# Two cross-attention and feed-forward layers on one core: the second feed-forward product turned round

### What is the reference?

```python
x = x + L0_xattn(layernorm(x), ctx, ctx, mask, ...)
x = x + L0_ffn(layernorm(x), ...)   # relu; a router keeps 4 of 16 blocks of hidden features per token
x = x + L1_xattn(layernorm(x), ctx, ctx, ...)
x = x + L1_ffn(layernorm(x), ...)
# both feed-forward blocks end in
y = jnp.einsum('bsh,he->bse', h, w2) + b2   # h: 8 x 512 x 1024, w2: 1024 x 256
```

### What does the change do?

The second product now keeps a 128x128 piece of `w2` stationary and moves all 512 tokens of the hidden chunk, so that its sums stand with features on the partitions, one PSUM bank for each half of the features (`dh`). After a batch's last chunk ScalarE copies both banks to `ysb` (the memory of `xnT`), TensorE turns them back with eight transposes in two halves into ring banks, VectorE adds each half to x, and in the end each half has its own store.

```diff
-                for tt in range(TB):
+                for dh in range(KT):
                     if r >= B:
                         u = first_slot(r, c) + 1
                     else:
-                        while len(placed.get(u, ())) >= (0 if u % 32 in F_SLOTS else 1 if u % 2 == 0 else 2):
+                        while len(placed.get(u, ())) >= (0 if u % 32 in F_SLOTS else 1):
                             u += 1
...
+    def z_at(t, s):
+
+        for half_ in range(2):
+            r = Y_DONE.get(8 * t + s - 2 - half_)
+            if r is not None:
+                return r, half_
+        return None
...
-            def second_product(r, c, tt):
+            def second_product(r, c, dh):
+
                 n = NC * r + c
-                if tt == 0:
+                if dh == 0:
                     pe.wait_ge(hlo, n + 1)
-                    if c == 0 and r > 0:
-                        pe.wait_ge(yout, 2 * r)
...
-                for m, (a, b) in enumerate(((0, 0), (0, 1), (1, 0))):
-                    last = pe.matmul(ps_y[:, tt // 2, tt % 2, :], hT[:, c % 2, a, tt * P:(tt + 1) * P], w2[:, b, c, :],
-                                     start=(c == 0 and m == 0 and tt % 2 == 0), stop=(c == NC - 1 and m == 2 and tt % 2 == 1),
-                                     skip_group_check=True)
-                if tt == TB - 1:
+                if c == 0 and r > 0:
+                    pe.wait_ge(yev, 2 * r - 1 + dh)
+                for m, (a, b) in enumerate(((0, 0), (1, 0), (0, 1))):
+                    last = pe.matmul(ps_y[:, dh, :], w2[:, b, c, dh * P:(dh + 1) * P], hT[:, c % 2, a, :],
+                                     start=(c == 0 and m == 0), stop=(c == NC - 1 and m == 2))
+                if dh == KT - 1:
                     last.then_inc(yp, 1)
+
+            def turn_back(r, half_):
+
+                pe.wait_ge(yev, 2 * (r + 1))
+                bank = bank_of(("z", r, half_))
+                for tt in range(2):
+                    at = slice((2 * half_ + tt) * P, (2 * half_ + tt + 1) * P)
+                    for dh in range(KT):
+                        last = pe.transpose(bank[:, (tt * KT + dh) * P:(tt * KT + dh + 1) * P], ysb[:, dh, at], ident_sb[:, :])
+                last.then_inc(qfilled, 1)
...
+            def sums(r):
+
+                act.wait_ge(yp, NC * (r + 1))
+                act.wait_ge(kfilled, KF["p", min(r + TB, RUNS - 1), 1, 0] + 1)
+                if r > 0:
+                    act.wait_ge(qfilled, QF["z", r - 1, 1] + 1)
+                for dh in range(KT):
+                    act.copy(ysb[:, dh, :], ps_y[:, dh, :]).then_inc(yev, 1)
...
                     u = 8 * t + s - 1
+                    if u in Y_DONE:
+                        sums(Y_DONE[u])
...
-            def add_y(r):
-                dve.wait_ge(yp, NC * (r + 1))
-                dve.wait_ge(xb2, r + 1)
-                for k in range(2):
-                    xi = x_sb[:, rows_of(r) + 2 * k:rows_of(r) + 2 * k + 2, :]
-                    dve.tensor_tensor(xi, ps_y[:, k], xi, ALU.add).then_inc(yout, 1)
+            def add_y(r, half_):
+                dve.wait_ge(qfilled, QF["z", r, half_] + 1)
+                if half_ == 0:
+                    dve.wait_ge(xb2, r + 1)
+                xi = x_sb[:, rows_of(r) + 2 * half_:rows_of(r) + 2 * half_ + 2, :]
+                dve.tensor_tensor(xi, ps[:, BANK["z", r, half_], :].rearrange("p (t d) -> p t d", t=2), xi, ALU.add).then_inc(qdrained, 1)
```

More of the change, by code:

```diff
@@ L124, in place_second @@
                     else:
-                        while len(placed.get(u, ())) >= (0 if u % 32 in F_SLOTS else 1 if u % 2 == 0 else 2):
+                        while len(placed.get(u, ())) >= (0 if u % 32 in F_SLOTS else 1):
                             u += 1
-                    placed.setdefault(u, []).append((r, c, tt))
+                    placed.setdefault(u, []).append((r, c, dh))
                     done = u
@@ L131, in merged @@
     S_AT = place_second()
-    Y_DONE = {u: x[0] for u, xs in S_AT.items() for x in xs if x[1:] == (NC - 1, TB - 1)}
+    Y_DONE = {u: x[0] for u, xs in S_AT.items() for x in xs if x[1:] == (NC - 1, KT - 1)}
+    def z_at(t, s):
[4 more added lines that the diff above has]
+        return None
     def narrow(t):
@@ L167, in slot_turns @@
             yield ("t", r), "dve", 0
+        if z_at(t, s) is not None:
+            yield ("z", *z_at(t, s)), "dve", 0
         if r is not None and r < B and s == 7:
@@ L295, in merged @@
         ps_o = ctx.enter_context(nc.psum_tensor("ps_o", [P, S], F32))
-        ps_y = ps[:, RING:RING_WIDE, :].rearrange("p r (t d) -> p r t d", t=2)
+        ps_y = ps[:, RING:RING_WIDE, :]
+        ysb = xnT
         wqk_in, wv_in, wo_in, bqk_in = sem("wqk_in"), sem("wv_in"), sem("wo_in"), sem("bqk_in")
@@ L313, in merged @@
         lgc, top, abs8, mrk, pnd = sem("lgc"), sem("top"), sem("abs8"), sem("mrk"), sem("pnd")
-        yp, yout, stored = sem("yp"), sem("yout"), sem("stored")
+        yp, yev, stored = sem("yp"), sem("yev"), sem("stored")
         G_IDENT, G_ONES, G_ROWS, G_ALL, V_SETUP = 5, 7, 9, 13, 9
@@ L410, in normal_in, with store @@
                 sp.dma_start(num[:, :], oscr[at:at + 2].rearrange("g (j r) c -> (g j) r c", r=32)[:, 0:DH, :]).then_inc(nld, 16)
-            def store(r):
-                sp.wait_ge(yout, 2 * (r + 1))
-                sp.dma_start(outt[:, rows_of(r):rows_of(r) + TB, :], x_sb[:, rows_of(r):rows_of(r) + TB, :]).then_inc(stored, 16)
+            def store(r, half_):
+                rows = slice(rows_of(r) + 2 * half_, rows_of(r) + 2 * half_ + 2)
+                sp.wait_ge(qdrained, QD["z", r, half_] + 1)
+                sp.dma_start(outt[:, rows, :], x_sb[:, rows, :]).then_inc(stored, 16)
             load_x(0)
@@ L480, in _ @@
                     if r is not None and r >= B:
-                        store(r)
-            sp.wait_ge(stored, 16 * B)
+                        store(r, 0)
+                        store(r, 1)
+            sp.wait_ge(stored, 32 * B)
         @block.tensor
@@ L495, in bank_of @@
                 if key == Y_BACK:
-                    pe.wait_ge(yout, 2 * B)
+                    pe.wait_ge(yev, 2 * B)
                 if BEFORE[key] is not None:
@@ L655, in step @@
                     lead = 1 if t < TAIL else 0
-                    for r, c, tt in seconds[:lead]:
-                        second_product(r, c, tt)
+                    for r, c, dh in seconds[:lead]:
+                        second_product(r, c, dh)
                     g = group_at(t, MR_LAG)
@@ L683, in step @@
                         turn_penalties(r)
+                    if z_at(t, s) is not None:
+                        turn_back(*z_at(t, s))
                     if 8 * t + s in F_AT:
                         first_product(*F_AT[8 * t + s])
-                    for r, c, tt in seconds[lead:]:
-                        second_product(r, c, tt)
+                    for r, c, dh in seconds[lead:]:
+                        second_product(r, c, dh)
                     if pv_at(t, s) is not None:
@@ L732, in turned_x @@
                     act.wait_ge(kfilled, KF["p", r - 1, 1, 0] + 1)
+                if r > TB and half_ == 0:
+                    act.wait_ge(qfilled, QF["z", min(r - TB, B) - 1, 1] + 1)
                 act.copy(xnT[:, :, 2 * half_ * P:(2 * half_ + 2) * P].rearrange("p k (t c) -> p t k c", t=2),
@@ L866, in statistics @@
                     else:
-                        dve.wait_ge(yout, 2 * (r - B + 1))
+                        dve.wait_ge(qdrained, QD["z", r - B, 1] + 1)
                     need(dve, mvd, TB * i, i)
@@ L948, in _ @@
                         route(r, s - 3)
+                    if z_at(t, s) is not None:
+                        add_y(*z_at(t, s))
                     if 8 * t + s - 1 in F_AT and F_AT[8 * t + s - 1][0] >= B:
                         hidden_low(*F_AT[8 * t + s - 1])
-                    if 8 * t + s - 1 in Y_DONE:
-                        add_y(Y_DONE[8 * t + s - 1])
                     r = at_step(t, STATS)
```

### Where does the old version spend its time?

The page is one execution under the profiler, slowest core; times in us unless marked ns, Lnnn a source line. Parts: engine busy times, 40 slices in busy tenths (PEclk is TensorE's granted clock), DMA queues, the critical chain, the costliest instruction groups (busy, mean ns, idle before and its releaser), DMA issues. The chain is left out here.

```text
span 1388.3 us, 22400 instructions
## 1 busy us (share of the span) xinstructions
PE 1296.0 (93%) x7670; PEld 625.3 (45%) x7670; DVE 846.7 (61%) x1601; ACT 787.5 (57%) x1490; POOL 592.6 (43%) x707
## 2 busy tenths in 40 slices
PE   3799999999999999999999999999999999999998
PEld 1322335444454544445444444323233233888887
DVE  3887866465565655655565565678778784344442
ACT  1277675555545555555555555576767778444443
POOL 6454453635436454454534543334433203543440
PEclk8699999999999999999999999999999999999999
DMA  5454542322413224232141321435435331000000
GB/s 153 95 130 134 136 121 62 88 48 84 101 55 89 44 74 102 64 89 50 63 100 47 90 59 53 100 105 146 125 89 123 107 83 56 26 30 16 31 16 31
DMA packets 107251, 111.62 MB, mean 80 GB/s; under 512 B 19840, under 2 KB 86144, under 8 KB 107136
## 3 DMA queue, kind: packets, MB, share of 16 engines
q1 hardware_dynamic: 95872, 93.11, 26.9%
q10 hardware_dynamic: 11264, 17.05, 3.6%
HBM read 63.21 MB, written 46.66 MB: 79 GB/s over the span
## 5 line engine op out<-in xcount | busy, mean ns | idle before, releaser
L841 DVE TENSOR_REDUCE nmax<-ps 128x1 bf16<-128x512 f32 x1024 | 652.7, 687 | 388.0 <-PE ps L508 386.4
L721 ACT ACTIVATE probs<-ps 128x512 f32<-128x512 f32 x1024 | 551.5, 597 | 430.6 <-PE ps L523 428.9
L537 PE MATMUL ps_o<-probs,v_sb 128*32 128x512 f32 x2048 | 272.9, 604 | 10.1 <-ACT oraw L754 6.4
L640 PE MATMUL ps<-w,hT 128*128 128x256 f32 x1536 | 244.7, 293 | 15.1 <-DVE x_sb L894 6.7
L640 PEld LDWEIGHTS ps<-w,hT 128*128 128x128 f32 x1536 | 201.3, 188 | 94.0 <-issue 71.7
L508 PE MATMUL ps<-stack 48*128 48x512 f16 x1024 | 216.6, 384 | 21.7 <-DMA stack<-img 16.4
L622 PE MATMUL ps<-xnTf,w 128*128 128x512 f32 x768 | 207.9, 406 | 4.5 <-ACT probs L721 3.4
L523 PE MATMUL ps<-stack 49*128 49x512 f16 x1024 | 203.5, 386 | 4.6 <-ACT probs L721 3.8
L523 PEld LDWEIGHTS ps<-stack 49*128 49x128 f16 x1024 | 49.8, 93 | 315.7 <-issue 168.4
L622 PEld LDWEIGHTS ps<-xnTf,w 128*128 128x128 f32 x768 | 134.7, 188 | 50.8 <-issue 17.7
L773 ACT ACTIVATE h<-ps,b 128x512 f32<-128x512 f32 x128 | 88.3, 690 | 97.3 <-PE ps L622 77.0
(11 more groups left out here) (81 smaller groups left out, 1074.5 us busy)
## 6 DMA issues: line engine op xcount, KB each, us to landing
img<-qhl SPq DMA_DIRECT2D x192, 128.0 KB
stack<-img SPq DMA_DIRECT2D x64, 384.0 KB, 5.9
oscr<-oraw ACTq DMA_DIRECT2D x64, 256.0 KB, 3.9
cT<-in_ctx SPq DMA_DIRECT2D x16, 512.0 KB, 3.7
rbc<-rscr SPq DMA_DIRECT2D x32, 256.0 KB
num<-oscr SPq DMA_DIRECT2D x32, 256.0 KB
x_sb<-in_x SPq DMA_DIRECT2D x8, 512.0 KB, 4.7
wraw<-in_L_ffn_w SPq DMA_DIRECT2D x32, 128.0 KB, 3.6
```

The costliest lines, as they stand in the source:

```text
L537: last = pe.matmul(ps_o[32 * j:32 * (j + 1), :], v_sb[:, r % 2, kt * H + (g % TB) * G + j, :], probs[:, n % 3, j, :], start=(kt == 0), sto ...
L640: last = pe.matmul(ps_y[:, tt // 2, tt % 2, :], hT[:, c % 2, a, tt * P:(tt + 1) * P], w2[:, b, c, :], start=(c == 0 and m == 0 and tt % 2 ...
L721: act.activation(probs[:, e % 3, j, :], ps[:, BANK["e", g, kt, j], :], ACT.Exp, scale=1.0 / DH**0.5).then_inc(kdrained, 1)
L841: dve.tensor_reduce(nmax[:, g % 2, c:c + 1], ps[:, BANK["s", g, qt, pair, a], :], AX_X, ALU.max).then_inc(qdrained, 1)
```

### How fast was the old version?

| what | value |
|---|---|
| median of three runs | 1390.28 us (1389.57 to 1391.27) |
| the profiled execution: its own time | 1390.4 us |
| span of its trace | 1388.3 us |
| TensorE busy, share of the span | 1296.0 us, 93% |
| VectorE, ScalarE, GpSimd busy | 61%, 57%, 43% |
| mean granted TensorE clock | 0.988 |
| a ScalarE copy of one PSUM bank (L754), mean | 582 ns |
| gelu or relu of a hidden chunk (L773), its cast in layer 1 (L778), mean | 690 ns, 621 ns |
| the low half on VectorE in the tail (L886), most often | 0.69 us |
| addition of `ps_y` to x (L894), mean of one of two | 681 ns |

### Faster or slower?

| | before | after |
|---|---|---|
| median | 1390.42 us (4 runs) | 1418.79 us (4 runs, 1417.93 to 1419.81) |
| profiled execution: its own time, span | 1390.4 us, 1388.3 us | 1419.81 us, 1417.7 us |
| last attention sums copied out (start of the copy) | 1184.2 us | 1174.9 us |
| from there to the end: the tail | 204.1 us | 242.8 us |

What follows compares the result with a forecast made beforehand. TensorE, busy 93% of the span, was taken to bound the kernel. Layer 0 gains 30 less 9, 21 us; the tail loses 15 us; 6 us net gives 1384 us, 8 times in 10 between 1372 and 1395.

Steps and rivals of the forecast that it cites:

- layer 0's feed-forward work: Layer 0, between attention work: 30 us from wider second-product passes less 9 us for transposes, 21 us gained.
- layer 1's tail: Layer 1's tail: wider passes worth nothing, transposes, border stalls and a later end together lose 15 us.
- the stall at a batch border: Seven batch borders of the tail: TensorE stalls 1.9 us, about 1 us more each than today, 7 us.
- The chain: Tail border: two ScalarE copies, then gelu, cast and low half, 3.3 us from last sum to next second product.
- TensorE's clock: Whole kernel: TensorE taken at the full granted clock in the stretches read; no cost for a fall.
- The term that was too large: Layer 0's second product: twelve 256-column passes become six of 512; 37 us over 64 chunks, taken as 30 us.
- Its case for a slower kernel: Layer 0: extra 55 ns a pass belongs to group starts, 11 us back, about 1403 us; chance of slower 0.22.
- The transposes: Layer 0: sixteen turns of four transposes, one per half batch, cost about 9 us.
- the wider form: Tail's second product: six passes of 512 columns take 1.56 us, as do twelve of 256; worth nothing.
- Four transposes: Per half batch: 0.60 us of TensorE, partly hidden by the next product, which starts 0.36 us after them.
- the sixteen turns of the tail: Tail: sixteen turns of four transposes each cost about 6 us.
- From its last second product to the end: End of the tail: the last batch ends 2 us later, with copies and turns ahead of its addition.

### Why was the prediction wrong?

The forecast was 1384 us: 21 us gained in layer 0's feed-forward work, 15 us lost in layer 1's tail. The measured 1418.79 us came about as 9.3 us gained up to the last attention sums and 38.7 us lost in the tail. The main cause of the loss is the place of the two copies of the finished sums on ScalarE, ahead of the next batch's gelu. With the copies moved behind it and all else kept, the kernel took 1387.35 us, 31.4 us less than the changed kernel and 0.26% less than the one before.

**The step that failed most: the stall at a batch border.** The prediction saw the copies ahead of the gelu, reckoned 3.3 us from the last sum to the next second product, and so a stall of 1.9 us and 7 us over seven borders. (Its own 1.9 less the 0.68 and 0.54 us lost before is 0.7 us each, 5 us in all; it rounded up.) At six of the seven borders the stall was 3.69 us. The chain was right up to its last link: the low half on VectorE was put in with 0.69 us, and took 2.65 us because it now fell beside GpSimd's bias addition. It ended 0.54 us after that addition did. With the bias addition moved away the same low half took 0.69 us and the stall was 1.73 us, close to the forecast one; at the seventh border, where the addition had run earlier, it was 1.73 us in the changed kernel too. The collision could have been read in the trace of before, where one low half a batch lasted about 2.80 us beside the same addition:

```profile
1233.10 2.40 POOL L1045 TENSOR_TENSOR x_sb<-x_sb,b_b 128x1024 f32<-128x1024 f32 x1
...
1233.25 2.80 DVE L886 TENSOR_TENSOR hT<-h,hT 128x512 fp32r<-128x512 f32 x1 [0.88 <-ACT hT L778]
```

There it fell one chunk later and cost TensorE at most 0.62 us a border. The Trainium skill, "SBUF — State Buffer", section "SBUF: two separate sides", says that VectorE and GpSimd share a pair of ports which one of them holds for a whole instruction while the other blocks, for a VectorE instruction with two SBUF inputs against one of GpSimd that reads SBUF. The trace agrees: both read two tiles in SBUF, GpSimd's addition started 0.23 us ahead, and the low half took 2.65 us instead of 0.69.

**The term that was missing: TensorE's clock.** The prediction took the granted clock as 1.00 throughout. Behind the six gaps of 3.7 us it fell to 0.50, that is 1.2 GHz, and at five of them the six passes of 512 columns took 2.30 to 2.73 us to the next start instead of 1.50; at the other the fall came just behind those passes. With the gap filled by 16 matmuls whose result nothing reads, the next second product started no earlier at these borders, the clock stayed at 1.00, and the way from there to the third second product of the batch was 12.4 us shorter in the six together: 2.1 us a fall. That kernel took 1409.31 us, 9.5 us less than the changed one, as its filler held up the seventh border by 1.4 us. The rest of the 31.4 us, about 19 us, is the waiting itself: the waits for the low half were 26.4 us in the changed kernel's tail and 7.9 us with the copies moved. "TensorE: Matmul & The Clock Gate" of the Trainium skill, in its part "The HAM clock gate", under "What's actually happening", has the array's clock set by how busy TensorE has been; here the fall stands at the end of the idle gap or right behind it, and goes when the gap is filled.

**The term that was too large: layer 0.** The prediction took 30 us for twelve passes of 256 columns becoming six of 512. Adding up, over four whole batches of both traces (437 to 781 us before, 435 to 774 us after), the time from each group's start to the next start less the waits, the second product took 16.5 us of a batch's 86.0 us before and 13.8 us of 84.6 us after: 2.7 us a batch, 21 us in eight. The prediction took 278 ns a pass from groups of six, which gives 37 us, and took off 7 us for groups of three; in those a pass is busy 321 ns. Its case for a slower kernel, in which most of a pass's extra time belongs to the start of its group, put 11 us in place of the 30: the measured 21 us lie between, and the loss came from the tail. The transposes cost 0.94 us a batch by the same count, 7.5 us against a forecast of 9. The waits that the trace lists between 250 and 890 us grew from 11.2 to 17.5 us, new ones being those for ring banks. The prediction had no change for these. That accounts for about 7 of the 9.3 us gained; the rest is not traced to a line.

**What held.** In the tail, where products follow one another, the wider form was forecast to be worth nothing, and it was: twelve passes of 256 and six of 512 both start the next group 1.40 us later at the full clock. Four transposes there take 0.36 us, as forecast. With the stall out of the way the tail lasted 210.1 us against 204.1 us before, and the sixteen turns of the tail, at 0.36 us each, are 5.8 us of the 6 forecast. From its last second product to the end the changed kernel took 8.3 us against 7.1 us before: 1.2 us more, where 2 were forecast.

**The order does it without the new mapping.** The kernel before, with two copies of a PSUM bank set at the same place on ScalarE, and VectorE's addition of the sums ahead of its low half, took 1416.5 us against 1390.58: a gap of 3.70 us at six borders and a fall of the clock behind five of them, with the old second product and no added transposes. VectorE's change of order was not tried by itself, but in that trace VectorE had finished the addition and idled 1.06 us for ScalarE's cast ahead of each of these low halves.

### What carries over to other kernels?

An engine that works in program order makes everything behind a wait late: a step added there should stand behind the work that the busiest engine needs next, even if its own input seems ready soon. Price a link of a delayed chain at the time that it will have where it lands, beside what the other engines then do, not at its usual time. Whether fewer, wider passes gain anything is read from the distance of starts in each stage: here it was 21 us where groups of three stood among other work and nothing where they were back to back.

### What did the runs show of the hardware?

- The low half on VectorE made next to no headway beside GpSimd's bias addition: in the changed kernel, with the addition moved, and with the copies alone in the old kernel, it ended 0.54 to 0.55 us after the addition ended (durations 2.65, 2.74 and 2.66 us, alone 0.69 us). The delay came along when the addition was moved.
- The six gaps of 3.7 us in TensorE's work in the changed kernel's tail each brought a stretch at 1.2 GHz; with the copies alone in the old kernel five of six such gaps did, and behind the third border the clock stayed at 1.00. With the bias addition moved, where gaps of up to 1.74 us were left, it stayed at 2.4 GHz until TensorE's work was over. One fall cost 1.3 to 2.5 us on top of the gap, by the distance of starts against the filled gap.
- Halving the weight loads gained nothing in the tail, where each pass has one: 117 ns from start to start for a pass of 256 columns (1.40 us for twelve), 233 ns for one of 512 (1.40 us for six).
